# Keeping the columns of each conv phase in another order, so that the three blocks of a conv read rows 64 bytes apart

**Trace summary.** How to read it: one execution, slowest core, us unless ns; L and a number is a source line. 1 busy time by engine, 2 the same in 40 slices (tenths; PEclk the granted TensorE clock), 3 DMA queues, 4 the chain that set the end, 5 groups by cost and what they waited for, 6 DMA issues and landing times.

```text
span 2560.9 us, 42996 instructions
## 1 busy us (share of the span) xinstructions
PE 2532.3 (99%) x11068; PEld 2065.6 (81%) x11068; DVE 1955.9 (76%) x5032; ACT 2100.3 (82%) x1937; POOL 16.2 (1%) x29
## 2 busy tenths in 40 slices
PE   7999999999999999999999999999999999999997
PEld 6888888888888888888888888888888888888885
DVE  8777777777777777777777777777777777777774
ACT  6888888888888888888888888888888888888884
POOL 2000000000000000000000000000000000000000
PEclk9999999999999999999999999999999999999999
DMA  7888888888888888888888888888888888888885
GB/s 256 317 322 319 319 322 320 316 321 326 319 315 323 325 318 318 322 326 318 318 322 323 320 319 322 322 317 319 325 319 316 323 325 319 317 322 326 318 302 224
DMA packets 334986, 809.31 MB, mean 316 GB/s; under 512 B 37370, under 2 KB 39426, under 8 KB 302210
## 3 DMA queue, kind: packets, MB, share of 16 engines
q1 hardware_dynamic: 332736, 807.69, 85.0%
q10 hardware_dynamic: 2242, 1.53, 0.2%
HBM read 137.97 MB, written 134.23 MB: 106 GB/s over the span
## 4 chain that ended last, share of the span: by engine, by line
PE 97%; DMA 1%; DVE 1%; ACT 0%; SPq 0%; issue 0%; DVEq 0%; ACTq 0%
PE pair L894 83%; PE quad L944 14%; PE pair L934 1%; DMA x_ch<-x_ph 0%; DVE partial L718 0%; DMA mix<-att_saved 0%; DMA x_ph<-in_small 0%; SPq L286 0%; SPq L338 0%; SPq L311 0%; DMA att_saved<-att 0%; ACT x_out L586 0%; ACT x_ch L439 0%; DVE operands L751 0%; ACT x_ph L592 0%
## 5 line engine op out<-in xcount | busy, mean ns | idle before, releaser
L894 PE MATMUL pair<-operands 128*128 128x512 f32 x9216 | 2167.7, 395 | 3.2 <-DVE operands L769 1.2
L894 PEld LDWEIGHTS pair<-operands 128*128 128x128 f32 x9216 | 1726.5, 188 | 391.5 <-issue 1.7
L501 ACT ACTIVATE x_ph<-pair,bias_now 128x512 f32<-128x512 f32 x512 | 352.9, 689 | 239.2 <-PE pair L894 239.2
L439 ACT COPY x_ch<-x_in 128x1024 f32<-128x1024 f32 x255 | 527.6, 2069 | 0.0
L492 ACT COPY x_out<-x_ch 128x1024 f32<-128x1024 f32 x252 | 520.7, 2066 | 0.0
L510 ACT ACTIVATE x_ph<-pair,bias_now 128x512 f32<-128x512 f32 x508 | 354.0, 697 | 189.1 <-PE pair L894 189.1
L751 DVE CAST operands<-x_ch 128x512 fp32r<-128x512 f32 x512 | 205.4, 422 | 323.3 <-DMA x_ch<-x_ph 323.3
L718 DVE SCALAR_TENSOR_TENSOR partial<-expert,mix,partial 128x128 f32<-128x128 f32 x1536 | 416.1, 347 | 0.0
L944 PE MATMUL quad<-operands 128*128 128x512 f32 x1536 | 374.2, 392 | 4.4 <-DVE operands L754 4.4
L944 PEld LDWEIGHTS quad<-operands 128*128 128x128 f32 x1536 | 289.5, 189 | 70.6 <-issue 5.0
L769 DVE TENSOR_TENSOR operands<-x_ph,operands 128x512 fp32r<-128x512 f32 x512 | 340.8, 687 | 0.0
(11 more groups left out here) (74 smaller groups left out, 191.0 us busy)
## 6 DMA issues: line engine op xcount, KB each, us to landing
x_ph<-x_ch SPq DMA_DIRECT2D x1024, 256.0 KB, 2.5
x_ch<-x_ph SPq DMA_DIRECT2D x1024, 256.0 KB, 2.6
x_in<-in_x SPq DMA_DIRECT2D x128, 1024.0 KB, 5.6
out<-x_out SPq DMA_DIRECT2D x128, 1024.0 KB, 4.3
x_out<-in_W SPq DMA_DIRECT2D x8, 144.0 KB, 4.3
expert<-in_e ACTq DMA_DIRECT2D x2, 512.0 KB, 8.6
mix<-att_saved SPq DMA_DIRECT2D x2, 512.0 KB, 6.6
x_ph<-in_small ACTq DMA_DIRECT2D x1, 458.5 KB, 3.5
```

The costliest lines, as they stand in the source:

```text
L439: nc.scalar.copy(x_ch[:, phases, :], x_in[:, slot, :].rearrange("c (n p) -> c p n", p=PH)[:, phases, :]).then_inc(x_cut, 1)
L501: nc.scalar.activation(x1_ph[:, g, :], conv_bank[g % 2], ACT.Identity, bias=bias1_now[:, g:g + 1]).then_inc(x1_ready, 1)
L894: mm = nc.tensor.matmul(conv_bank[g % 2], w[l][:, m, g, :], x[:, g, m:m + N], start=(m == 0 and x is hi and w is w_hi), stop=(m == BLK - 1 ...
```

**Old kernel.**

| what | value |
|---|---|
| median of three runs | 2561.23 us |
| the profiled execution: its time, its span | 2562.97 us, 2560.9 us |
| mean granted TensorE clock | 0.997 of full speed |
| TensorE matmuls busy | 2532.3 us (99%) |
| TensorE weight loads busy | 2065.6 us (81%) |
| VectorE busy | 1955.9 us (76%) |
| ScalarE busy | 2100.3 us (82%) |
| share of 16 DMA engines, the main queue | 85.0% |
| the chain that ended last: TensorE's share | 97% (line 894, the convs: 83%; line 944, the middle: 14%) |

**Task.**

```python
x = x + conv9(x, W0) + (cond @ c0.T)[:, :, None] + bias     # grouped conv, 4 groups, 9 taps, padding 4
x = x + einsum(sum_k att1[b,k]*E1[k], x) + att1 @ bias_k1   # 8 experts mixed by a softmax of a small MLP of cond
x = x + einsum(sum_k att2[b,k]*E2[k], x) + att2 @ bias_k2
x = x + conv9(x, W3) + (cond @ c3.T)[:, :, None] + bias
```

**Patch.** The columns of a phase are no longer kept in their natural order. Column n = s * 32 + k (s one of SEG = 16 segments, k one of RUN = 32 places) is kept at place k * 16 + s. The neighbouring column then lies 16 elements (64 bytes) further, so block m reads at offset m * 16. The halo is 16 columns on each side (ROW = 544 in place of 516). For x, the halo comes out of the cut itself: x_in has a margin of zeros of four positions at each end, and the cut reads 34 places of each segment in place of 32. For x3, ScalarE writes the halo with two more activations for each half, 2 phases x 15 columns each, out of the middle layer's PSUM; the outermost column stays zero. The join reads the phases back in the new order. The weights' blocks and groups are spaced by 144 and 416 elements in place of 529 and 132.

```diff
-    ROW = 516
-    LEFT = 2
+    SEG = 16
+    RUN = N // SEG
+    EDGE = HALO * SEG
+    ROW = N + 2 * EDGE
+    MARGIN = HALO * PH
...
-        COLUMN = C + ROW - N
-        SHIFT = G * COLUMN + 1
-        WEIGHTS = BLK * N + C
+        NEXT_BLOCK = C + SEG
+        NEXT_GROUP = BLK * C + ROW - N
+        WEIGHTS = G * BLK * C + C
...
         x_hi, x_lo, x3_hi, x3_lo = (
-            operand(G * ROW).rearrange("c (g n) -> c g n", g=G)[:, :, LEFT:LEFT + N + 2 * HALO]
+            operand(G * ROW).rearrange("c (g n) -> c g n", g=G)
...
-            blocks = columns[:, LEFT:LEFT + BLK * SHIFT].rearrange("r (m s) -> r m s", s=SHIFT)
-            return blocks[:, :, 0:G * COLUMN].rearrange("r m (g o) -> r m g o", g=G)[:, :, :, 0:C]
+            return bass.AP(tensor=columns.tensor, offset=columns.offset,
+                           ap=[columns.ap[0], [NEXT_BLOCK, BLK], [NEXT_GROUP, G], [1, C]])
...
+        def segments(rows, first, runs):
+            lead, kind = list(rows.ap[:-1]), rows.ap[-1][0]
+            return bass.AP(tensor=rows.tensor, offset=rows.offset + first * kind,
+                           ap=[*lead, [kind, SEG], [SEG * kind, runs]])
+        def phases_of_x(slot, phases):
+            row = x_in[:, slot, :]
+            return bass.AP(tensor=row.tensor, offset=row.offset + phases.start,
+                           ap=[row.ap[0], [1, phases.stop - phases.start], [PH * RUN, SEG],
+                               [PH, RUN + 2 * HALO]])
+        def cut_of(slot, half):
+            phases = slice(half * PH // 2, (half + 1) * PH // 2)
+            return segments(x_ch[:, phases, :], 0, RUN + 2 * HALO), phases_of_x(slot, phases)
+        def joined(slot):
+            return (x_out[:, slot, :].rearrange("c (s k p) -> c p s k", s=SEG, p=PH),
+                    x4_ch[:, :, :].rearrange("c p (k s) -> c p s k", s=SEG))
...
-                nc.scalar.copy(x_ch[:, phases, :],
-                               x_in[:, slot, :].rearrange("c (n p) -> c p n", p=PH)[:, phases, :]
-                               ).then_inc(x_cut, 1)
+                to, of = cut_of(slot, half)
+                nc.scalar.copy(to, of).then_inc(x_cut, 1)
...
-                nc.scalar.copy(x_out[:, slot, :].rearrange("c (n p) -> c p n", p=PH)[:, phases, :],
-                               x4_ch[:, phases, :]).then_inc(x_joined, 1)
+                to, of = joined_phases(slot, half)
+                nc.scalar.copy(to, of).then_inc(x_joined, 1)
...
-                    nc.scalar.activation(x3_ch[:, phases, :], mid_bank[:, phases, :], ACT.Identity,
-                                         bias=bias3_now[:, :]).then_inc(x3_ready, 1)
+                    for to, of in ((EDGE + N, 1), (1, N - EDGE)):
+                        nc.scalar.activation(x3_ch[:, phases, to:to + EDGE - 1],
+                                             mid_bank[:, phases, of:of + EDGE - 1], ACT.Identity,
+                                             bias=bias3_now[:, :]).then_inc(x3_ready, 1)
+                    nc.scalar.activation(x3_ch[:, phases, EDGE:EDGE + N], mid_bank[:, phases, :],
+                                         ACT.Identity, bias=bias3_now[:, :]).then_inc(x3_ready, 1)
...
-                        mm = nc.tensor.matmul(conv_bank[g % 2], w[l][:, m, g, :], x[:, g, m:m + N],
+                        mm = nc.tensor.matmul(conv_bank[g % 2], w[l][:, m, g, :], x[:, g, m * SEG:m * SEG + N],
```

More of the change, by code:

```diff
@@ L84, in in_phase @@
         def in_phase(columns):
-            blocks = columns[:, LEFT:LEFT + BLK * SHIFT].rearrange("r (m s) -> r m s", s=SHIFT)
-            return blocks[:, :, 0:G * COLUMN].rearrange("r m (g o) -> r m g o", g=G)[:, :, :, 0:C]
+            return bass.AP(tensor=columns.tensor, offset=columns.offset,
+                           ap=[columns.ap[0], [NEXT_BLOCK, BLK], [NEXT_GROUP, G], [1, C]])
         w_hi, w_lo = ([in_phase(operand(WEIGHTS)) for l in range(2)] for _ in range(2))
         m_hi, m_lo = (operand(C) for _ in range(2))
-        x_in = sb("x_in", [C, ODD, L])
-        x_ch = sb("x_ch", [C, PH, N])
-        x_ph = sb("x_ph", [C, G, N])
+        x_in = sb("x_in", [C, ODD, L + 2 * MARGIN])
+        x_ch = sb("x_ch", [C, PH, ROW])
+        x_ph = sb("x_ph", [C, G, ROW])
         x1_ph = sb("x1_ph", [C, G, N])
         x1_ch = sb("x1_ch", [C, PH, N])
-        x3_ch = sb("x3_ch", [C, PH, N])
-        x3_ph = sb("x3_ph", [C, G, N])
+        x3_ch = sb("x3_ch", [C, PH, ROW])
+        x3_ph = sb("x3_ph", [C, G, ROW])
         x4_ph = sb("x4_ph", [C, G, N])
@@ L173, in cond_resid_kernel @@
         taps_placed = [sem(f"conv_taps_placed{l}") for l in range(2)]
+        margins_zeroed = sem("margins_of_x_in_zeroed")
         zeroed = sem("ident_ones_halos_filled")
@@ L234, in cond_resid_kernel @@
         mid_done = sem("middle_phase_done")
-        x3_ready = sem("x3_half_evacuated")
+        x3_ready = sem("x3_half_or_edge_evacuated")
         x3_moved = [sem(f"x3_group{g}_moved_to_phase_rows") for g in range(G)]
@@ L246, in cond_resid_kernel @@
         x_stored = [sem(f"x_stored{n}") for n in range(ODD)]
-        ALL_ZEROED = 2 + 4 * 2
+        PARTS = 2 * 3
+        ALL_ZEROED = 2 + 2 * 2
         def wait(eng, s, value):
@@ L265, in columns_of, with joined_phases @@
                       for w in (w_hi, w_lo)))
+        def segments(rows, first, runs):
[13 more added lines that the diff above has]
+                    x4_ch[:, :, :].rearrange("c p (k s) -> c p s k", s=SEG))
+        def joined_phases(slot, half):
+            phases = slice(half * PH // 2, (half + 1) * PH // 2)
+            return tuple(t[:, phases, :, :] for t in joined(slot))
         def joined_columns(slot, half):
-            columns = slice(half * N // 2, (half + 1) * N // 2)
-            return (x_out[:, slot, :].rearrange("c (n p) -> c p n", p=PH)[:, :, columns],
-                    x4_ch[:, :, columns])
+            part = slice(half * SEG // 2, (half + 1) * SEG // 2)
+            return tuple(t[:, :, part, :] for t in joined(slot))
         block = ctx.enter_context(nc.Block())
@@ L278, in load @@
             def load(b, slot):
-                sp.dma_start(x_in[:, slot, :], x_rows[b, :, :, :]).then_inc(x_loaded[slot], DMA)
+                sp.dma_start(x_in[:, slot, MARGIN:MARGIN + L], x_rows[b, :, :, :]).then_inc(x_loaded[slot], DMA)
             def move_x(b):
@@ L307, in move_x3 @@
             def move_x3(b):
-                sp.wait_ge(x3_ready, 2 * b + 2)
+                sp.wait_ge(x3_ready, PARTS * (b + 1))
                 for g in range(G):
-                    sp.dma_start(x3_ph[:, g, :], x3_ch[of_group(g), :, :]
+                    sp.dma_start(x3_ph[:, g, 1:ROW - 1], x3_ch[of_group(g), :, 1:ROW - 1]
                                  ).then_inc(x3_moved[g], DMA)
@@ L402, in _ @@
         def _(pool):
+            pool.memset(x_in[:, :, 0:MARGIN], 0.0).then_inc(margins_zeroed, 1)
+            pool.memset(x_in[:, :, MARGIN + L:L + 2 * MARGIN], 0.0).then_inc(margins_zeroed, 1)
             pool.memset(band[0][:, :, :, :], 0.0).then_inc(band_zeroed, 1)
@@ L405, in _ @@
             pool.memset(ones[:, :], 1.0).then_inc(zeroed, 1)
-            for h in (x_hi, x_lo, x3_hi, x3_lo):
-                for edge in (h[:, :, 0:HALO], h[:, :, N + HALO:N + 2 * HALO]):
+            for h in (x3_hi, x3_lo):
+                for edge in (h[:, :, 0:1], h[:, :, ROW - 1:ROW]):
                     pool.memset(edge.bitcast(f32), 0.0).then_inc(zeroed, 1)
@@ L437, in cut @@
                     wait(act, x_moved, DMA * G * b)
-                phases = slice(half * PH // 2, (half + 1) * PH // 2)
-                nc.scalar.copy(x_ch[:, phases, :],
-                               x_in[:, slot, :].rearrange("c (n p) -> c p n", p=PH)[:, phases, :]
-                               ).then_inc(x_cut, 1)
+                to, of = cut_of(slot, half)
+                nc.scalar.copy(to, of).then_inc(x_cut, 1)
             def round_x(b):
@@ L446, in round_x @@
                 wait(act, conv1_done, G * b)
-                nc.scalar.copy(x_hi[:, :, HALO:N + HALO], x_ph[:, :, :]).then_inc(x_hi_ready, 1)
+                nc.scalar.copy(x_hi[:, :, :], x_ph[:, :, :]).then_inc(x_hi_ready, 1)
             act.dma_start(small, a["small"]).then_inc(small_loaded, DMA)
@@ L459, in _ @@
                                      ).then_inc(h1_ready, 1)
+            act.wait_ge(margins_zeroed, 2)
             cut(0, 0, 0, 0)
@@ L474, in _ @@
             for g in range(G):
-                nc.scalar.copy(x_hi[:, g, HALO:N + HALO], x_ph[:, g, :]).then_inc(x_hi_first, 1)
+                nc.scalar.copy(x_hi[:, g, :], x_ph[:, g, :]).then_inc(x_hi_first, 1)
             act.wait_ge(bias1_done, 1)
@@ L551, in _ @@
                 groups = slice(half * G // 2, (half + 1) * G // 2)
-                nc.scalar.copy(x_hi[:, groups, HALO:N + HALO], x_ph[:, groups, :]
+                nc.scalar.copy(x_hi[:, groups, :], x_ph[:, groups, :]
                                ).then_inc(x_hi_first, 1)
@@ L626, in _ @@
```

(24 more changed lines are left out.)

**Estimate beforehand.** TensorE was taken to bound the kernel, its matmuls busy 99% of the span. 2561 us less 39.6 us for faster conv matmuls plus 4 us for stalls and program ends gave 2526 us, between 2512 and 2585 us.

**After the run.** The edit hardly moved the run time (-0.46%).

The changed kernel takes 2548.97 us (median of five runs, 2548.27 to 2551.1) against 2561.23 us before: 12.3 us less, a ratio of 0.9954 with a 95% interval of 0.9943 to 0.9965. The forecast was 2526 us, so about a third of the forecast gain came.

A forecast was written before the change was run, and what follows sets the result against it.

The forecast's parts named there:

- TensorE's pace sets the time: Whole kernel: TensorE's matmuls, busy 99% of the span, bound it; only their pace or a new stall moves the end.
- The difference between conv and middle, taken as 4.3 ns a matmul: TensorE: 72 conv matmuls at 232.6 ns each against the middle's 12 at 228.3 ns, same width, types and clock.
- The start on 64 bytes as the cause of that difference: Conv operands on TensorE: starting off multiples of 64 bytes slows them; on such multiples each matmul loses 4.3 ns.
- The term of 39.6 us: Convs on TensorE: the gain if 9,216 conv matmuls lose 4.3 ns each.
- Added work on ScalarE, 1.4 us a batch and hidden: ScalarE: larger cuts, four small activations and wider rounding add about 1.4 us a batch, fitting some 3.3 us of idle time.
- 4 us were allowed: Whole kernel: allowance of 4 us in all for stalls and the ends of the program.
- The way to the slower side, strides adding up on both sides of the copies: ScalarE's cuts and joins: some 3.1 us each, 4.1 us more a batch, kernel near 2830 us; slower had chance 0.24.

**Why the prediction was wrong.**

- **TensorE's pace sets the time: right.** Its matmuls were busy 99% of the span before and after. A batch became 107 ns shorter at the median, 103 ns on average, 12.9 us over the 125 batches of the loop, and near the start of the program 0.4 us were given back: the 36 conv matmuls behind the second mixed matrix begin at 51.8 us and not at 51.4. The sign of the change and its place were forecast rightly.
- **The difference between conv and middle, taken as 4.3 ns a matmul: nearly the right size, by luck.** 16.75 us / 72 counts the first interval of each batch, which follows two short matmuls and is 320 ns before, 314 after, and 314 too with every address at a multiple of 128 elements: no layout that was run removes it. Without it the old conv went at 231.4 ns and not 232.6. The middle's 228.3 ns was too high as well, since four of its first five intervals are 228 to 236 ns and the later ones 227 to 228. The two errors nearly cancel: with every address at a multiple of 128 elements the convs became 293 ns a batch shorter, 4.1 ns a matmul.
- **The start on 64 bytes as the cause of that difference: the step that failed.** The forecast gave the convs the middle's pace once every operand started on a multiple of 64 bytes. They went at 230.1 ns after the change (again without the first interval), 1.3 ns faster than before, while the middle went from 228.5 to 227.5 ns. The term of 39.6 us was 95 ns a batch in the convs, 12 us. The main cause of the measured outcome is this: a matmul's interval depends on its addresses in two ways, on where rows and weights start and on the distance, modulo 256 bytes, between a matmul's rows and the weights loaded beside it (the next matmul's), and the new layout leaves a distance of 16 elements (64 bytes) at both steps from one block to the next in each group. With matmuls alone on the chip the old conv's addresses gave 231.9 ns, the new one's 229.9, the middle's 226.7; the middle's with only the weights moved by 16 elements, all starts still on 64 bytes, 233.3, and with rows and weights moved together 226.9; with both moved together by one element, off 64 bytes, 237.7. In the full kernel, all steps put at multiples of 128 elements (leaving out the neighbouring columns) took 2522.1 us, near the 2526 us that the forecast had given the change, with the same accumulations and waits; and the changed kernel with the weights' blocks 128 in place of 144 elements apart took 2584.0 us, slower than before. How much of the gain is due to the starts and how much to the distances is not shown, nor what in the chip makes either cost.
- **Added work on ScalarE, 1.4 us a batch and hidden: right.** It was 1.19 us. The old kernel with only the new addresses and none of the added work took 2547.0 us against 2549.0, so the added work costs at most 1.9 us, where 4 us were allowed. About 1 us of the difference is slow matmuls at the start of the program (21 at 427 ns from start to start against 14); the kernel with all addresses at multiples of 128 elements, which has none of the added work, had 22 of them.
- **The way to the slower side, strides adding up on both sides of the copies: it did not happen.** The join went from 2066 to 2080 ns, the cut kept its 2.0 ns an element. The Trainium skill, in "SBUF — State Buffer", section "Door 1: The DMA port swizzle", says that each access in a new 16-byte line pays a penalty. The strides of ScalarE here agree as far as they go: a stride of 16 bytes on one side already cost about twice an unstrided instruction (the copy into phases took 2.02 ns an element before, the rounding of x 1901 ns for 2,048 elements, 0.93 ns each), and a second strided side of 64 bytes no more.
- **The sum.** The convs gave 71 x 1.26 = 89 ns a batch and 6 ns at their first interval, the middle 12 ns; 128 batches are 13.7 us, and the old kernel with only the new addresses gained 14.0. Less the 1.9 us between that kernel and the changed one that makes 12.1 us, and 12.3 were measured. The forecast had 39.6 - 4.

The Trainium skill says, in "SBUF — State Buffer", section "Who interferes with whom", that TensorE and ScalarE never wait on anyone. The runs agree for TensorE: in the old kernel with only the new addresses the last six of the eight conv groups of a batch took 2069 ns each, with ScalarE, VectorE and the DMAs at work, and 2070 ns with them idle, every interval the same to 1 ns.

**What to carry to other kernels.**

When the same engine runs the same instruction at two paces in two stages, list every way in which the operands differ before naming one, and take the first interval of each stage out of the mean. Where TensorE swaps weights at every matmul, as here with float32 operands in two parts, start rows and weights on multiples of 64 bytes and place them so that the distance between a matmul's rows and the weights loaded beside it, the next matmul's, stays a multiple of 256 bytes, at the steps between blocks and groups too; the blocks run here had a mean of 227 ns only where both held (or with both operands moved together by 32 bytes). A few lines of matmuls alone on the chip show within one run which layout is worth building. Here the weights' spacing alone moved a kernel bound by TensorE by 35 us, 1.4%.

**What the hardware showed that was not expected.**

- The interval of a float32r matmul of 512 columns with its own weights has a lowest mean of 226.7 ns over 72 of them (granted clock 0.999 and 1.000 in the two runs of matmuls alone), and addresses alone lift the mean of a block to as much as 237.7 ns (rows and weights both one element off), 5%. The Trainium skill, in "TensorE: Matmul & The Clock Gate", section "Wait — 56ns, not 53.3ns?", has 215.7 ns for a run of matmuls of 512 columns; no run here reached that, and all of them here load weights at each matmul.
- Which weights count is the next matmul's: with a matmul's rows and its own weights at distance 0 throughout, a 16-element distance to the weights loaded beside it at two steps in nine still made 229.9 ns out of 226.7. The distance counts modulo 64 elements: rows moved by 48 and weights moved by 16 both went at 233.3.
- A disturbance lasts. With all steps at multiples of 128 elements, the short matmuls of the mixed matrix are followed by intervals of 314 235 233 236 224 231 236 228 233 231 ns before every later one is 227. The middle before the change began with 226 236 228 232 231 and then held 227 to 228: part of the middle's own time was the convs' doing, and it fell by 12 ns a batch though its own starts stayed on 64 bytes and its distances at multiples of 64 elements. With all steps at multiples of 128 elements in the convs it held 227 from its first matmul on.
- The pattern repeats from batch to batch: over 125 batches of the kernel before, nearly every interval inside the convs has a standard deviation of 0.5 ns or less.
